# Two-layer graph attention on 8 cores: copies, maximum steps and the final sum over heads are moved

### What does this kernel compute?

```python
# layer 1: one head, 4096 nodes, 64 features
Wh = h @ W
e = leaky(Wh @ a_src [:, None] + Wh @ a_dst [None, :], 0.2)
x = x + elu(softmax(where(adj > 0, e, NEG_BIG), axis=1) @ Wh)
# layer 2: 8 heads, edge classes (the adjacency's values, clipped)
Q, K, V = h @ Qw + Qb, h @ Kw + Kb, h @ Vw + Vb
e = S1[rows[:, None], kidx] + S2[rows[None, :], kidx]
e = where(valid, leaky(e, 0.2), 0.0)
out = einsum('ijh,jhd->ihd', softmax(e, axis=1), Vh).reshape(n, h * d)
x = x + (out @ Pw + Pb)
```

### What does the change do?

On ScalarE, the copies of the transposed weights and of `hT` stand ahead of a cast instead of behind it, and earlier; TensorE makes the weights one step earlier, and the sums for the mean one step later. The steps of both maxima stand at other places in the order. At the end, TensorE adds the heads of the new and the old sums in PSUM, with an identity as weights, where VectorE did two additions and a reduction; GpSimd scales 5 heads of the old sums, not 4.

```diff
-            SQUARES_AT = {(0, 5): 0, (1, 1): 1, (1, 3): 2, (2, 0): 3}
+            SQUARES_AT = {(0, 4): 0, (1, 1): 1, (1, 2): 2, (2, 1): 3}
                     if p > 0 and g == 0:
                         sums_out(p - 1)
+                        if p > 1:
+                            pair_hT(p - 2)
+                    if p == 0 and g == 0:
+                        weights_qk()
+                    if p == 0 and g == 1:
+                        weights_v()
-                    if p == 0 and g == 6:
+                    if p == 0 and g == 5:
                         h_means()
...
-                    if p == 0 and g == 2:
-                        weights_qk()
                     if p == 0 and g == 3:
-                        weights_v()
-                    if p == 0 and g == 4:
                         weights_s()
-                    if p > 1 and g == 1:
-                        pair_hT(p - 2)
...
-                    if p == NP - 1 and jt == 30:
+                    if p == NP - 1 and jt == 31:
                         dve.wait_ge(bmE_ps, 1)
...
-                FINISH_AT, LN_AT = {24: 0, 25: 1, 26: 2, 27: 3, 28: 4, 30: 5}, 37
+                FINISH_AT, LN_AT = {24: 0, 25: 1, 26: 2, 27: 3, 28: 4, 30: 5}, 41
...
-                    if p == 80:
+                    if p == 92:
                         dve.wait_ge(t_sb, NI)
...
-                    if p == 92:
+                    if p == 97:
                         dve.wait_ge(bm_tr, 1)
...
-                    if p == 100:
+                    if p == 108:
                         dve.wait_ge(bm_ps, 1)
...
                 for m, b in enumerate((0, 1, 3, 4)):
                     h = 4 * (b // 3) + 2 * (b % 3)
                     dve.wait_ge(proj_ps, m + 1)
-                    link.mark(nc.vector.tensor_tensor(
+                    nc.vector.tensor_tensor(
                         accT[:, :, h:h + 2, :],
                         ps[:, (2, 5, 6, 7)[m], :].rearrange("p (b h f) -> p b h f", b=IB, f=F),
-                        wide(fab[:, 1, :])[:, :, h:h + 2, :], ALU.mult))
-                link.after_all()
-                dve.wait_ge(old_p, 1)
-                link.mark(nc.vector.tensor_tensor(O[:, :, 0:4, :], O[:, :, 0:4, :], accT[:, :, 0:4, :], ALU.add))
-                dve.wait_ge(old_s, IB * 4)
-                link(nc.vector.tensor_tensor(O[:, :, 4:H, :], O[:, :, 4:H, :], accT[:, :, 4:H, :], ALU.add))
-                link(nc.vector.tensor_reduce(res[:, :, :], O[:, :, :, :].rearrange("p b h f -> p b f h"), AX.X, ALU.add))
-                nc.vector.tensor_tensor(res[:, :, :], res[:, :, :], x1[:, :, :], ALU.add).then_inc(fstep, 1)
+                        wide(fab[:, 1, :])[:, :, h:h + 2, :], ALU.mult).then_inc(new_s, 1)
+                dve.wait_ge(total_ps, 1)
+                nc.vector.tensor_tensor(res[:, :, :], ps[:, 0, 0:IB * F].rearrange("p (b f) -> p b f", f=F), x1[:, :, :],
+                                        ALU.add).then_inc(fstep, 1)
...
-                        values(0).then_inc(pe_quad, 1)
+                        values(0, 0, 2)
                         pe.wait_ge(accT_done, last_seg * 6)
...
                         last.then_inc(den_tr, 1)
+                        values(0, 2, 4).then_inc(pe_quad, 1)
                         values(1).then_inc(pe_quad, 1)
...
+                def total(a, h, first=False, last=False):
+                    return nc.tensor.matmul(ps[:, 0, 0:IB * F], identF[:, :], a[:, :, h, :], start=first, stop=last)
+                for m in range(2):
+                    pe.wait_ge(new_s, m + 1)
+                    for h in (2 * m, 2 * m + 1):
+                        total(accT, h, first=(h == 0))
+                pe.wait_ge(old_p, 1)
+                for h in range(OLD_P):
+                    total(O, h)
+                pe.wait_ge(new_s, 3)
+                for h in (4, 5):
+                    total(accT, h)
+                for h in range(OLD_P, H):
+                    pe.wait_ge(old_s, (h - OLD_P + 1) * IB)
+                    total(O, h)
+                pe.wait_ge(new_s, 4)
+                total(accT, 6)
+                total(accT, 7, last=True).then_inc(total_ps, 1)
```

More of the change, by code:

```diff
@@ L66, in graph_attention_share @@
     ACT_WH = 5
+    OLD_P = 5
     WH_BANK = (5, 6, 7, 4, 0, 1, 2, 3)
@@ L237, in graph_attention_share @@
         fab_made, old_p, old_s = sem("fab_made"), sem("old_p"), sem("old_s")
-        scaled = sem("scaled")
+        scaled, new_s, total_ps = sem("scaled"), sem("new_s"), sem("total_ps")
         den_done, den_tr, den_got, proj_ps = sem("den_done"), sem("den_tr"), sem("den_got"), sem("proj_ps")
@@ L379, in program @@
                 nc.gpsimd.tensor_tensor(
-                    O[:, :, 0:4, :], O[:, :, 0:4, :],
-                    fab[:, 0, :].rearrange("p (b h) -> p b h", h=H)[:, :, 0:4].unsqueeze(3).to_broadcast([P, IB, 4, F]),
-                    ALU.mult).then_inc(old_p, 1)
+                    O[:, :, 0:OLD_P, :], O[:, :, 0:OLD_P, :],
+                    fab[:, 0, :].rearrange("p (b h) -> p b h", h=H)[:, :, 0:OLD_P].unsqueeze(3)
+                    .to_broadcast([P, IB, OLD_P, F]), ALU.mult).then_inc(old_p, 1)
                 link.n = base
@@ L683, in wrap_up @@
                 def wrap_up(jt):
-                    if jt in (4, 5, 8, 9):
-                        t_out({4: 4, 5: 5, 8: 6, 9: 7}[jt])
                     if jt == 4:
                         pair_elu(NP - 1)
-                    if jt == 7:
+                    if jt in (5, 6, 10, 11):
+                        t_out({5: 4, 6: 5, 10: 6, 11: 7}[jt])
+                    if jt == 8:
                         pair_hT(NP - 1)
-                    if jt == 13:
+                    if jt == 14:
                         act.wait_ge(tab_in, 5)
@@ L744, in program @@
                 act.wait_ge(merged, last_seg - 1)
-                for b in range(IB):
-                    for h in range(4, H):
+                for h in range(OLD_P, H):
+                    for b in range(IB):
                         nc.scalar.activation(O[:, b, h, :], O[:, b, h, :], ACT.Copy,
@@ L948, in _ @@
                             .then_inc(bmE_in, 1)
-                    if p == NP - 1 and jt == 25:
+                    if p == NP - 1 and jt == 24:
                         dve.wait_ge(bmE_tr, 1)
                         link.mark(nc.vector.tensor_reduce(bm8E[:, :], ps[0:H, 5, 0:P], AX.X, ALU.max))
-                    if p == NP - 1 and jt == 26:
+                    if p == NP - 1 and jt == 25:
                         link.after_all()
                         nc.vector.tensor_copy(bmrepE[:, :], bm8E[:, :].to_broadcast([H, P])).then_inc(bmE_rep, 1)
-                    if p == NP - 1 and jt == 30:
+                    if p == NP - 1 and jt == 31:
                         dve.wait_ge(bmE_ps, 1)
@@ L1055, in wrap_up @@
                         finish_step(NP - 1, FINISH_AT[p])
-                    if p in (32, 36):
+                    if p in (32, 40):
                         elu_step(NP - 1, 0 if p == 32 else 1)
@@ L1059, in wrap_up @@
                         pair_ln(NP - 1, p - LN_AT, square=True)
-                    if p == 55:
+                    if p == 58:
                         dve.wait_ge(own_sb, 2)
@@ L1064, in wrap_up @@
                                                           bmcE[:, :].unsqueeze(1).to_broadcast([P, IB, H]), ALU.add))
-                    if p == 57:
+                    if p == 60:
                         link.after_all()
@@ L1068, in wrap_up @@
                                                                  in1=LE[:, :, :], op0=ALU.mult, op1=ALU.max))
-                    if p == 59:
+                    if p == 62:
                         dve.wait_ge(x1_kept, 1)
@@ L1073, in wrap_up @@
                                                           pb[:, :].unsqueeze(1).to_broadcast([P, IB, F]), ALU.add))
-                    if p == 60:
+                    if p == 66:
                         link.mark(nc.vector.tensor_reduce(bmp[:, 0, H:n * H],
                                                           bt[:, 0:JE, H:n * H].rearrange("p t c -> p c t"), AX.X, ALU.max))
-                    if p == 80:
+                    if p == 92:
                         dve.wait_ge(t_sb, NI)
@@ L1081, in wrap_up @@
                                                           bt[:, JE:NT, cols].rearrange("p t c -> p c t"), AX.X, ALU.max))
-                    if p == 82:
+                    if p == 94:
                         link.after_all()
                         nc.vector.tensor_tensor(bmx[:, cols], bmp[:, 0, cols], bmp[:, 1, cols], ALU.max).then_inc(bm_in, 1)
-                    if p == 92:
+                    if p == 97:
                         dve.wait_ge(bm_tr, 1)
                         link.mark(nc.vector.tensor_reduce(bm8[cols, :], ps[cols, 6, 0:P], AX.X, ALU.max))
-                    if p == 93:
+                    if p == 98:
                         link.after_all()
```

(38 more changed lines are left out.)

### Where does the old version spend its time?

How to read it: one execution, slowest core, us unless ns; L and a number is a source line. 1 busy time by engine, 2 the same in 40 slices (tenths; PEclk the granted TensorE clock), 3 DMA queues, 4 the chain that set the end, 5 groups by cost and what they waited for, 6 DMA issues and landing times.

```text
span 656.7 us, 9533 instructions; the slowest of 8 cores (653.2 to 656.7 us)
## 1 busy us (share of the span) xinstructions
PE 597.7 (91%) x3542; PEld 199.0 (30%) x3542; DVE 579.4 (88%) x862; ACT 423.4 (64%) x893; POOL 22.5 (3%) x19
## 2 busy tenths in 40 slices
PE   5568999987999969979998999999999999799994
PEld 4223433223332412422222233332233322132222
DVE  6893797897699797969989999999988999999987
ACT  4785969779387654934567866774965664466613
POOL 0000000000000000000000000000000008300001
PEclk9797899997999999998999999999999999999998
DMA  8999789999999732100000300000000000000000
GB/s 252 305 333 292 258 264 338 309 344 345 307 346 346 283 129 81 48 1 0 1 1 0 129 1 1 1 1 0 1 1 1 1 2 0 1 1 1 1 1 12
DMA packets 11765, 77.84 MB, mean 119 GB/s; under 512 B 2137, under 2 KB 2169, under 8 KB 3138
## 3 DMA queue, kind: packets, MB, share of 16 engines
q1 hardware_dynamic: 11714, 77.18, 35.1%
HBM read 76.88 MB, written 0.29 MB: 118 GB/s over the span
## 4 chain that ended last, share of the span: by engine, by line
PE 57%; DVE 16%; DMA 12%; ACT 7%; issue 6%; SPq 1%; DVEq 0%; ACTq 0%
PE ps L1492 31%; PE ps L1499 16%; DMA raw<-in_adj 12%; DVE T L864 6%; DVE T L995 4%; ACT pos L400 3%; PE ps L1299 2%; PE ps L1309 2%; PE ps L1535 2%; DVE T0s L995 2%; ACT bt L493 1%; PE ps L1356 1%; ACT R L624 1%; PE ps L1377 1%; DVE res L1164 1%
## 5 line engine op out<-in xcount | busy, mean ns | idle before, releaser
L995 DVE SCALAR_TENSOR_TENSOR T<-R,th,M 128x512 f32<-128x512 f32 x336 | 233.8, 765 | 3.4 <-PE ps L1499 3.4
L864 DVE SCALAR_TENSOR_TENSOR T<-r,th,pos 128x1024 f32<-128x1024 f32 x128 | 159.0, 1278 | 38.8 <-PE ps L1309 25.1
L1492 PE MATMUL ps<-T,Ws 128*64 128x512 f32 x672 | 152.8, 598 | 5.3 <-DVE T L995 5.2
L400 ACT ACTIVATE pos<-raw 128x2048 bf16<-128x2048 int32 x64 | 120.6, 1906 | 51.9 <-DVE T L864 34.6
L648 ACT ACTIVATE Ws<-h,bt 128x64 f32<-128x64 f32 x512 | 129.4, 335 | 22.1 <-PE ps L1492 11.5
L1299 PE MATMUL ps<-T,wh 128*64 128x512 f32 x512 | 124.4, 618 | 6.0 <-DVE T L864 5.9
L995 DVE SCALAR_TENSOR_TENSOR T0s<-R,th,M 128x512 f32<-128x512 f32 x176 | 119.9, 744 | 2.5 <-PE ps L1499 2.0
L1499 PE MATMUL ps<-T,bt 128*32 128x512 f32 x672 | 81.8, 604 | 5.8 <-DVE T L995 5.8
L1492 PE MATMUL ps<-T0s,Ws 128*64 128x512 f32 x352 | 80.8, 597 | 1.4 <-DVE T0s L995 1.2
L638 ACT ACTIVATE M<-Mt,onesF 128x512 bf16<-128x512 bf16 x64 | 46.2, 722 | 51.9 <-DVE T L995 34.2
L1492 PEld LDWEIGHTS ps<-T,Ws 128*64 128x64 f32 x672 | 45.8, 136 | 104.6 <-issue 100.8
(11 more groups left out here) (217 smaller groups left out, 310.4 us busy)
## 6 DMA issues: line engine op xcount, KB each, us to landing
raw<-in_adj SPq DMA_DIRECT2D x64, 1024.0 KB, 16.8
R<-row_scores SPq DMA_DIRECT2D x3, 2048.0 KB, 8.8
r<-layer_row_scores SPq DMA_DIRECT2D x3, 512.0 KB, 20.0
xs<-in_x SPq DMA_DIRECT2D x2, 512.0 KB, 5.4
A0s<-in_qkv SPq DMA_DIRECT2D x1, 390.0 KB
bt<-in_a SPq DMA_DIRECT2D x1, 256.0 KB
row_scores<-sT SPq DMA_DIRECT2D x1, 144.0 KB
bt<-in_Pw SPq DMA_DIRECT2D x1, 128.0 KB
```

The lines of the kernel that those rows point to most:

```text
L400: nc.scalar.activation(pos[:, u // 2 % PN, :, u % 2 * CH:(u % 2 + 1) * CH], raw[:, u % RS, :, :], ACT.Relu)\
L864: nc.vector.scalar_tensor_tensor(out=T0[:, num % TS, :], in0=r0[:, p % 2, :], scalar=th0[:, jt:jt + 1], in1=pos[:, (p * NG1 + jt // UJ) % ...
L995: p = nc.vector.scalar_tensor_tensor(out=T[u][:, h, :], in0=R[g % 2][:, h, :], scalar=th[:, jt, S * H + h:S * H + h + 1], in1=M[:, u, :], ...
L1492: last = nc.tensor.matmul(ps[p0:p0 + F, 3 * Q + hh // 2, :], Ws[:, u, h, :], T[u][:, h, :], start=(jt == j0), stop=(jt == j1 - 1))
```

### What were the times without the change?

| What | Value |
| --- | --- |
| median of 3 runs | 661.56 us (657.98 to 663.54) |
| profiled execution, its time | 658.59 us |
| its span, slowest core | 656.7 us (cores 653.2 to 656.7) |
| TensorE (PE) busy | 597.7 us, 91% |
| VectorE (DVE) busy | 579.4 us, 88% |
| ScalarE (ACT) busy | 423.4 us, 64% |
| GpSimd (POOL) busy | 22.5 us, 3% |
| chain that ended last | PE 57%, DVE 16%, DMA 12%, ACT 7%, issue 6% |

### What was predicted before the run?

The prediction took adjacency transfers to pace the first layer and VectorE's waits and sums to bound later places. Its terms, -1.5 + 1.2 - 3.2 + 0.8 = -2.7 us, gave 659 us from 661.56, range 651 to 665.

### What happened to the run time?

New time over old: 0.9665, so faster.

After the change the kernel takes 639.67 us (median of 4 runs, 639.2 to 639.97) beside 662.55 us before: ratio 0.9665, 95% interval 0.9615 to 0.9715. That is 22 us, eight times the gain in the prediction's sum. Runs in which one die was disturbed are left out of every comparison, and what a part is worth is taken from the ratio of the runs that are left.

What follows compares the result with a forecast made beforehand.

Steps and rivals of the forecast that it cites:

- The first layer: 40 to 90 us: adjacency transfers set the pace (DMA share 0.84); earlier weight copies free raw buffers slightly sooner, -1.5 us.
- The first maximum: Second layer's start: VectorE's four small steps go later, ScalarE's first exponentials begin about 1.2 us later, VectorE waits: +1.2 us.
- The second maximum: Second layer's first segment: VectorE idled 0.82, 1.82 and 1.84 us before three steps; moved later, inputs are ready: -3.2 us.
- The tail: Kernel's end: 16 identity products on TensorE, about 7.7 us, replace 6.0 us of VectorE additions and reduction: +0.8 us.

### Why was the prediction wrong?

The prediction gave 659 us from 662, with a range from 651 to 665; the kernel took 639.67. Main cause, shown by a kernel that has only these: five small pieces of work moved in the order of their engines (ScalarE's copies of the weights and of the transposed rows `hT`, the first maximum's steps, the ELU's exponentials, the second maximum's steps), and with them went waits of 0.8 to 9.0 us that TensorE and VectorE had spent on them. The five alone took 638.49 us beside 661.28, ratio 0.9676, against 0.9665 for the whole change.

**The first layer: the transfers set the pace, copies moved ahead add no capacity, -1.5 us.** This step failed. It took the DMA share of 0.84 from 40 to 90 us for the cause, and it was an effect. TensorE had written the transposed weights by 37.9 us. ScalarE copied them at 51.62 us, because the copy stood in its queue behind casts of 1.9 us and other pieces of 1 to 1.9 us; of these 13.7 us ScalarE itself waited only 1.6, for transfers. TensorE stood from 43.3 to 52.3 us. The timeline of the kernel before shows both ends (start, length, instruction, idle time before and its releaser):

```profile
51.62 0.65 ACT L462 ACTIVATE bt<-ps 128x260 f32<-128x260 f32 x2
...
52.31 1.11 PE L1245 MATMUL ps<-bt 128*64 128x64 f32 x8 [9.01 <-ACT bt L462]
```

The Trainium skill, "TensorE: Matmul & The Clock Gate", section "Architectural detail: the array is 16× 32×32, not 1× 128×128", calls ScalarE's queue strictly first in, first out; the trace agrees, with an input ready 13.7 us before its copy of 0.65 us.

With TensorE still, VectorE's eight buffers of terms were full (7.3 us idle), and its step that makes the classes out of a raw buffer came late, since it stands between the terms. SyncE may not fill that buffer again before: it waited 24.0 us for this step from 65 to 90 us. There, and not during TensorE's wait, the DMA share is low, and there TensorE is busy without a break, with what it had to catch up. The windows view of the kernel before, and its waits view for SyncE from 65 to 90 us:

```profile
40.00:65.00 25.00, 15.99 (x122) 6.84 (x122) 14.22 (x12) 18.68 (x24) 0.00 (x0) 0.80 0.98 307
65.00:90.00 25.00, 25.00 (x148) 9.34 (x142) 19.52 (x17) 21.08 (x22) 0.00 (x0) 0.93 0.70 250
...
SPq L320 <- DVE code L281: 24.0, 3, 9.0
```

The other seven cores show the same, with a DMA share of 0.83 to 0.90 from 65 to 90 us and TensorE busy for all of it. With the three weight copies moved alone, the share there is 0.99 to 1.00 on all eight cores, and the kernel took 656.08 us beside 660.48: -3.8 us by the ratio, not -1.5. The wait of 5.4 to 9.0 us was worth no more than that: with it gone, TensorE idled 2.0 to 4.0 of the 25 us in which it had caught up before.

**The copy of the transposed rows.** The prediction had no term for it. TensorE stood 4.43 us for it in the third pass, and 0.55 us in the fourth, in the trace on which the prediction was made:

```profile
158.68 0.57 ACT L546 ACTIVATE hT<-ps 128x512 f32<-128x512 f32 x1
...
159.40 1.09 PE L1356 MATMUL ps<-pairI,A0s 128*128 128x64 f32 x4 [4.43 <-ACT hT L546]
```

With this copy alone moved the kernel took 654.1 us beside 661.28, -6.3 us, the largest of the parts together with the next one.

**The ELU's exponentials.** No term either. VectorE stood 5.84 us for two ScalarE instructions of 0.62 and 0.63 us. They were queued behind a score copy that itself waited 7.24 us for TensorE:

```profile
289.98 0.41 ACT L552 ACTIVATE bt<-ps 128x288 f32<-128x288 f32 x1 [7.24 <-PE ps L1377]
290.29 0.62 ACT L533 ACTIVATE sq<-h 128x512 f32<-128x512 f32 x1
290.94 0.63 ACT L535 ACTIVATE sq<-sq 128x512 f32<-128x512 f32 x1
...
291.68 0.69 DVE L905 SCALAR_TENSOR_TENSOR xs<-sq,xs 128x512 f32<-128x512 f32 x1 [5.84 <-ACT sq L535]
```

With these two lines alone swapped the kernel took 654.38 us beside 660.48, -6.2 us. This wait lies in the very segment of which the prediction listed three shorter ones; the rows that it gives jump from 255.83 to 327.21 us, and the wait ended at 291.68.

**The first maximum: +1.2 us, because ScalarE's first exponentials begin later.** The wait ahead of it was missed: TensorE stood 4.53 us for VectorE's row of the maximum, and that is gone. Between the row sums of the third pass and the broadcast the slowest cores gained 2.7 us. The delay that was forecast is also there: VectorE waits 1.30 and 0.55 us for the first exponentials, where before it waited 0.15 us. What is lost again up to the scores of block 4, 1.4 us, lies on TensorE, behind a new wait for ScalarE's copy of the last row sums: the next eight products take 3.33 us, not 1.94. The first two lines are of the kernel before, the third of the kernel after:

```profile
244.93 0.38 PE L1451 MATMUL ps<-identF,bmrepE 8*128 8x8 f32 x2 [4.53 <-DVE bmrepE L954]
...
266.12 1.94 PE L1492 MATMUL ps<-T0s,Ws 128*64 128x512 f32 x8 [0.25 <-ACT A0s L527]
...
254.24 3.33 PE L1489 MATMUL ps<-T0s,Ws 128*64 128x512 f32 x8 [4.07 <-ACT A0s L528]
```

Net -1.3 us by these events. This part was not timed alone; the five together less the four timed alone leave 1.4 us, which the intervals do not tell from nothing.

**The second maximum: its steps, moved later, find their inputs ready, -3.2 us.** Right. With these steps alone moved the kernel took 656.9 us beside 660.48, -3.7 us, and the waits of 0.82, 1.82 and 1.84 us were gone.

**The tail: 16 products of 256 columns, 7.7 us on TensorE in place of 6.0 on VectorE, +0.8 us.** Right in its mechanism, a little too large: the products ran 7.1 us, from 626.37 to 633.44, and the way from the first projection to the final addition grew from 10.62 to 10.79 us. The sums on TensorE neither pay nor cost.

So the error lies above all in what was never listed: the waits of 5.8, 4.5 and 4.4 us had no term, that of 9.0 us stood behind a term of 1.5 us with another cause, and only the three of 0.8 to 1.8 us were priced as what they were. The view that ranks the waits of each engine names all four.

### What carries over to other kernels?

Before a change of order is judged, list for each engine its longest waits for small instructions of another one (a copy, a row, a broadcast), and look where in its own queue that small instruction stands: a copy of 0.65 us behind casts cost TensorE 9.0 us. A transfer queue at less than full share can be the effect of such a wait; ask what kept its buffers from coming free. The length of a wait does not tell what it is worth: 9.0 us on the slowest core gave 3.8, since TensorE could catch up behind it; 5.8 us gave 6.2; 4.4 and 0.6 us together gave 6.3. Time the parts alone and together; here four of them added up to 20.0 us of 21.4.

### What did the runs show of the hardware?

A wait cost TensorE more than its length. After the 4.43 us idle the granted clock averaged 0.54 from 158 to 168 us, so most of the stretch lay at the lower of its two levels, 1.2 instead of 2.4 GHz, and eight products took 1.93 us, not 1.06; with the copy moved the clock there was 1.00. The Trainium skill, "TensorE: Matmul & The Clock Gate", section "What's actually happening", names the same two levels and has the lower one follow idling; the trace agrees. The 38 instructions behind the wait took 8.5 us in all and 4.9 with the copy moved, so the wait and the slow stretch behind it cost TensorE 8 us; the whole kernel gained 6.3 (interval 4.3 to 8.5).

The two ways to add up 16 blocks of 128 x 256 numbers cost nearly the same here: VectorE took 6.0 us for two additions and a reduction whose reading steps over the heads (3.59 us alone), TensorE 7.1 us for 16 products with an identity in fp32, partly while its inputs were still being made.
